# The last softmax row tile of a two-layer graph kernel, made in two halves of 1024 columns

## The diff under test

For the last row tile (15) alone, the exp, the cast to `p_hi`, the subtraction to `p_lo` and the two transposes are each made as two operations on 1024 columns, in the order exp, cast, exp, cast on ScalarE. Each exp leaves its own row sum and VectorE adds the two. SyncE issues hi and lo of half 0, then hi and lo of half 1, behind the same wait for the product of tile 13. TensorE waits for the two transposes of half 0 ahead of the first 24 matmuls of the product and for those of half 1 ahead of the other 24. The store of tile 13 keeps its place behind the last transpose. The other 15 tiles are as they were.

```diff
--- before.py
+++ after.py
@@ -112,6 +112,7 @@
         top = sb("top", [P, 1])
         exp_bias = sb("exp_bias", [P, 1])
         den = sb("den", [P, 1])
+        den_parts = sb("den_parts", [P, 2])
         den_r = sb("den_r", [P, NT])
         out_t = [sb(f"out_t{i}", [P, D]) for i in range(2)]
         p_hi = [sb(f"p_hi{i}", [P, N], F16) for i in range(2)]
@@ -177,6 +178,11 @@
         top_done = sem("top_done")
         bias_done = sem("bias_done")
         exp_done = sem("exp_done")
+        exp_part_done = sem("exp_part_done")
+        p_hi_part_done = sem("p_hi_part_done")
+        p_lo_part_done = sem("p_lo_part_done")
+        pt_hi_part_loaded = [sem(f"pt_hi_part_loaded{i}") for i in range(2)]
+        pt_lo_part_loaded = [sem(f"pt_lo_part_loaded{i}") for i in range(2)]
         den_r_done = sem("den_r_done")
         p_hi_done = sem("p_hi_done")
         p_lo_done = sem("p_lo_done")
@@ -267,6 +273,14 @@
                 sp.wait_ge(p_lo_done, t + 1)
                 sp.dma_start_transpose(t_lo[b][:, :, :], p_lo[b][:, :]).then_inc(pt_lo_loaded[b], 16)
 
+            def turn_last_prob(h):
+
+                hs, js = slice(h * HALF, (h + 1) * HALF), slice(h * NT // 2, (h + 1) * NT // 2)
+                sp.wait_ge(p_hi_part_done, h + 1)
+                sp.dma_start_transpose(t_hi[1][:, js, :], p_hi[1][:, hs]).then_inc(pt_hi_part_loaded[h], 16)
+                sp.wait_ge(p_lo_part_done, h + 1)
+                sp.dma_start_transpose(t_lo[1][:, js, :], p_lo[1][:, hs]).then_inc(pt_lo_part_loaded[h], 16)
+
             for b in range(2):
                 load_adj2(b, b, first=True)
             for t in range(2):
@@ -276,10 +290,12 @@
                 load_adj2(t + 2, t % 2)
                 turn_prob(t, t % 2)
                 store_out(t - 2, t % 2)
-            for t in range(NT - 2, NT):
-                turn_prob(t, t % 2)
-                store_out(t - 2, t % 2)
-            for t in range(NT - 2, NT):
+            turn_prob(NT - 2, 0)
+            store_out(NT - 4, 0)
+            sp.wait_ge(prod_done, 2 * NT - 2)
+            for h in range(2):
+                turn_last_prob(h)
+            for t in range(NT - 3, NT):
                 store_out(t, t % 2)
             for b in range(2):
                 sp.wait_ge(out_stored[b], 16 * (NT // 2))
@@ -528,8 +544,13 @@
             with pe.Fori(2, NT - 1, 2) as t:
                 for b in range(2):
                     layer2_step(t + b, b)
-            for b in range(2):
-                prob_product(NT - 2 + b, b)
+            prob_product(NT - 2, 0)
+            pe.wait_ge(z_done, 2 * NT - 2)
+            for g in range(NG):
+                if g % 2 == 0:
+                    pe.wait_ge(pt_hi_part_loaded[g // 2], 16)
+                    pe.wait_ge(pt_lo_part_loaded[g // 2], 16)
+                product_group(1, g, v_split)
 
 
         @block.scalar
@@ -681,7 +702,24 @@
                 for b in range(2):
                     layer2_step(t + b, b)
             layer2_step(NT - 2, 0, y=False)
-            layer2_step(NT - 1, 1, y=False)
+
+            def last_exp(h):
+                hs = slice(h * HALF, (h + 1) * HALF)
+                nc.scalar.activation(prob[1][:, hs], score[:, hs], ACT.Exp, scale=2.0, bias=exp_bias[:, :],
+                                     accum_out=den_parts[:, h:h + 1]).then_inc(exp_part_done, 1)
+
+            def last_hi(h):
+                hs = slice(h * HALF, (h + 1) * HALF)
+                act.wait_ge(exp_part_done, h + 1)
+                nc.scalar.copy(p_hi[1][:, hs], prob[1][:, hs]).then_inc(p_hi_part_done, 1)
+
+            act.wait_ge(p_lo_done, NT - 2)
+            act.wait_ge(bias_done, NT)
+            last_exp(0)
+            act.wait_ge(pt_hi_loaded[1], turned_count(NT - 3, 1))
+            last_hi(0)
+            last_exp(1)
+            last_hi(1)
 
 
         @block.vector
@@ -968,8 +1006,15 @@
                 for b in range(2):
                     layer2_step(t + b, 1 - b)
             layer2_step(NT - 1, 1, y=False)
+            dve.wait_ge(pt_lo_loaded[1], turned_count(NT - 3, 1))
+            for h in range(2):
+                hs = slice(h * HALF, (h + 1) * HALF)
+                dve.wait_ge(p_hi_part_done, h + 1)
+                nc.vector.tensor_tensor(p_lo[1][:, hs], prob[1][:, hs], p_hi[1][:, hs],
+                                        ALU.subtract).then_inc(p_lo_part_done, 1)
+            dve.wait_ge(exp_part_done, 2)
+            nc.vector.tensor_tensor(den[:, :], den_parts[:, 0:1], den_parts[:, 1:2], ALU.add).then_inc(exp_done, 1)
             row_sum(NT - 1)
-            prob_lo(NT - 1, 1)
             for t in range(NT - 3, NT):
                 attend(t, t % 2)
                 out_tile(t, t % 2)
```

## The program it belongs to

```python
def _L0_gnn_ref(cur, incidence_m):
    mask = incidence_m > 0
    head = mask.astype(incidence_m.dtype)
    head = head / jnp.maximum(jnp.sqrt(jnp.sum(head * head, axis=-1, keepdims=True)), 1e-12)
    inc = incidence_m + head
    return (inc @ cur) / jnp.sum(inc, axis=-1, keepdims=True)

def _L1_gnn_ref(x, spatial_encoding, edge_encoding, Wq, bq, Wk, bk, Wv, bv):
    q = x @ Wq.T + bq
    k = x @ Wk.T + bk
    v = x @ Wv.T + bv
    a = q @ k.T / jnp.sqrt(256) + spatial_encoding + edge_encoding
    return jax.nn.softmax(a, axis=-1) @ v

x = _layernorm(x + _L0_gnn_ref(x, adj))
x = _layernorm(x + _L1_gnn_ref(x, adj, adj, Wq, bq, Wk, bk, Wv, bv))
```

## The kernel as it stood

| | |
|---|---|
| time, median of 3 runs | 339.28 us (337.61, 339.28, 339.47) |
| the profiled execution: its own time, its span | 337.65 us, 335.8 us |
| mean granted clock of TensorE in it | 0.997 of full speed |
| busy: PE, DVE, ACT, POOL | 93%, 73%, 54%, 15% |
| last residual (`z`) starts, last `out_t` ends, span ends | 331.03, 333.60, 335.8 us |

### Profiler output for the unedited kernel

How to read it: one execution, slowest core, us unless ns; L and a number is a source line. 1 busy time by engine, 2 the same in 40 slices (tenths; PEclk the granted TensorE clock), 3 DMA queues, 4 the chain that set the end, 5 groups by cost and what they waited for, 6 DMA issues and landing times.

```text
span 335.8 us, 7247 instructions
## 1 busy us (share of the span) xinstructions
PE 313.1 (93%) x2524; PEld 242.6 (72%) x2524; DVE 245.5 (73%) x564; ACT 180.6 (54%) x258; POOL 50.1 (15%) x90
## 2 busy tenths in 40 slices
PE   0799998999999999999989999999999999999974
PEld 0588787999998988998537766677666776667763
DVE  3899898888888888956567777666876668766561
ACT  1656898888888888543344444442244432344400
POOL 1111225222222222212000000000000000000010
PEclk9999999999999999999999999999999999999998
DMA  6963334333333333300278999897769888693560
GB/s 205 385 271 126 127 125 147 125 121 132 113 122 122 125 125 125 126 0 0 67 192 198 276 232 251 227 245 185 224 193 245 218 209 209 192 245 86 141 143 31
DMA packets 77136, 55.65 MB, mean 166 GB/s; under 512 B 67776, under 2 KB 72768, under 8 KB 73280
## 3 DMA queue, kind: packets, MB, share of 16 engines
q1 hardware_dynamic: 77120, 55.45, 57.2%
HBM read 36.57 MB, written 2.10 MB: 115 GB/s over the span
## 4 chain that ended last, share of the span: by engine, by line
issue 52%; PE 33%; DVE 6%; DMA 3%; ACT 2%; SPq 1%; POOL 1%; POOLq 0%; DVEq 0%; ACTq 0%
PE ps_o L385 20%; PE ps_s L378 7%; DMA adj_s<-in_adj 3%; PE ps_t L412 3%; PE ps_t L419 2%; DVE inc L697 2%; DVE x_split L775 1%; ACT mask L547 1%; DVE t_lo L707 1%; DVE inc L793 1%; PE ps_t L397 1%; POOL rstd L310 1%; ACT t_hi L553 1%; ACT sign L541 1%; DVE mask L782 0%
## 5 line engine op out<-in xcount | busy, mean ns | idle before, releaser
L385 PE MATMUL ps_o<-v_split,t_hi 128*128 128x256 f16 x512 | 84.7, 273 | 2.1 <-DMA t_lo<-p_lo 2.0
L385 PE MATMUL ps_o<-x_split,t_hi 128*128 128x256 f16 x480 | 81.7, 273 | 0.2 <-DVE t_lo L707 0.2
L385 PE MATMUL ps_o<-v_split,t_lo 128*128 128x256 f16 x256 | 69.8, 273 | 0.0
L385 PE MATMUL ps_o<-x_split,t_lo 128*128 128x256 f16 x240 | 65.4, 273 | 0.0
L385 PEld LDWEIGHTS ps_o<-v_split,t_hi 128*128 128x128 f16 x512 | 50.0, 98 | 11.3 <-DVE z L715 2.3
L707 DVE TENSOR_TENSOR t_lo<-ps_s,t_hi 128x512 f16<-128x512 f32 x64 | 43.3, 685 | 16.5 <-ACT t_hi L553 16.5
L385 PEld LDWEIGHTS ps_o<-x_split,t_hi 128*128 128x128 f16 x480 | 46.3, 98 | 6.1 <-DVE t_lo L707 0.8
L310 POOL TENSOR_TENSOR rstd<-var_eps,minus_half 128x1 f32<-128x1 f32 x32 | 20.3, 634 | 198.2 <-DVE var_eps L722 198.2
L495 PE MATMUL ps_s<-xt_hi,yt_hi 128*128 128x512 f16 x128 | 48.5, 379 | 1.4 <-DVE chunk_max L889 1.4
L495 PE MATMUL ps_s<-xt_lo,yt_hi 128*128 128x512 f16 x128 | 48.5, 379 | 0.0
L495 PE MATMUL ps_s<-xt_hi,yt_lo 128*128 128x512 f16 x128 | 48.5, 379 | 0.0
(11 more groups left out here) (90 smaller groups left out, 431.9 us busy)
## 6 DMA issues: line engine op xcount, KB each, us to landing
adj_s<-in_adj SPq DMA_DIRECT2D x30, 1024.0 KB, 5.5
adj_s<-in_adj SPq DMA_DIRECT2D x4, 512.0 KB, 6.7
xs<-in_x SPq DMA_DIRECT2D x4, 512.0 KB, 8.1
out<-out_t SPq DMA_DIRECT2D x16, 128.0 KB, 2.4
wq_s<-in_wq SPq DMA_DIRECT2D x1, 256.0 KB, 5.6
wk_s<-in_wk SPq DMA_DIRECT2D x1, 256.0 KB, 5.6
wv_s<-in_wv_t SPq DMA_DIRECT2D x1, 256.0 KB, 9.8
t_hi<-p_hi SPq DMA_TRANSPOSE x16, 3.7
```

Of the source, the lines that this page charges most:

```text
L385: last = nc.tensor.matmul(ps_o[b][:, 0:D], left[:, j, :], right[:, j, c:c + D], start=(j == 0 and a == 0), stop=(j == NT - 1 and a == 2))
```

## On the chip

The kernel needs nearly the same time, 0.44% less.

| | before | changed |
|---|---|---|
| time, median of 15 runs | 337.64 us (337.44 to 339.47) | 336.54 us (336.04 to 337.81) |
| ratio, 95% interval | | 0.9956 (0.9938 to 0.9974) |
| profiled execution: own time, span | 337.65, 335.8 us | 337.61, 335.7 us |
| last `z` starts, last `out_t` ends | 331.03, 333.60 us | 330.95, 333.51 us |

The change makes the kernel 0.44% faster. The ratio is 1.5 us of 337.64, as far apart as the means (338.27 and 336.77 us); the medians lie 1.1 us apart. Six of the fifteen times of the kernel before lie between 339.07 and 339.47 us, the others between 337.44 and 337.72. One thing is needed to read the profile: the 15 times of the changed kernel fall in two groups, ten from 336.04 to 336.71 and five from 337.51 to 337.81 us, and this profiled execution is of the slower group. The first experiment supplies a trace of the other group.

A forecast was written before the change was run, and what follows sets the result against it. The prediction took TensorE's 2.03 us wait for tile 15's low transpose as the removable time, with the last products then back to back. Closing it sums to 2.0 us (0.6%), giving 337.2 us, range 335.5 to 338.5.

The forecast's parts named there:

- the band to which it gave 0.34: Whole kernel: a time within 0.5% of the kernel before, chance 0.34, against 0.60 for faster and 0.06 for slower.
- the 2.0 us: End of the second stage: the predicted gain, 0.6%, from closing TensorE's pause; no more possible with products back to back.
- the pause of 2.03 us ahead of the last product: TensorE idle from 323.47 to 325.50 us until tile 15's low transpose lands; predicted to close with halves.
- up to the last row tile nothing changes: Everything ahead of tile 15: claimed unchanged, so that only the end of the second stage counts.
- the landing of the halves: Tile 15's half transposes: likely both in time for TensorE, free at 323.47 us and reaching half 1 near 326.2.
- at half that cost: Likely case: half transposes at half a whole one's cost, landing near 321.5 and 324 us, both in time.
- bad case: Each half holds the queue 1.6 us and lands 3.7 us after issue: 323.4 and 326.6 us, about 0.4 us lost.

The follow-up runs named there:

- The first experiment: The changed kernel run again with no edit, beside its variants on the same chip: 336.25 us, ratio 0.9955 (0.9940 to 0.9970) to the kernel before.

## Review

### Why the prediction was right in direction and mechanism, and which steps missed

The forecast was 337.2 us, a gain of 2.0, with 0.60 for faster by over 0.5%. The kernel came out faster by 0.44% (336.54 against 337.64 us, ratio 0.9956, 0.9938 to 0.9974), which falls in the band to which it gave 0.34, not the one it held likeliest. The measured time lay inside the range given, 335.5 to 338.5, but that is in part luck of the base: the 2.0 us were taken off 339.28, the median of three times of which two lay near 339.4. From the median of fifteen, 337.64 us, the same sum gives 335.6, and the kernel took 0.9 us more than that. Direction and mechanism held; the size was about 1.5 us by the ratio instead of 2.0.

**Main cause of the gain: the separate wait.** The forecast said that the pause of 2.03 us ahead of the last product would close, as the first 24 matmuls need only half 0. It did: in an undisturbed execution of the changed kernel (336.16 us) TensorE ran through, with no pause at all behind 300 us. With the same halves but one joint wait for all four transposes, TensorE stood 2.24 us and the kernel took 338.56 us at the least and 339.98 in the median. Making halves by itself brought nothing here: with the joint wait the last one landed at 326.36 us, 2.1 us after TensorE had come free, where the last whole transpose of the kernel before had landed at 325.36 us, 1.9 us after. The gain is the overlap of 24 matmuls with that landing.

**The step that failed: "up to the last row tile nothing changes".** The operations were indeed the same, but not their addresses. The change declares a small tensor `den_parts` ahead of `p_hi` and `p_lo`, the sources of all transposes, and so puts these 32 bytes further, off the multiples of 256 bytes on which they had lain. Every transpose of the second layer became slower: a 256-byte packet took 22 ns instead of 18, a whole transpose landed in 4.3 us instead of 3.7. From the head of the second layer to the exp of tile 15 the four kernels with the shift needed 143.83 to 143.96 us, the three without it 143.18 to 143.39, so the shift costs 0.6 us between the means. Moving that one declaration behind `p_lo` brought back 18 ns, 3.7 us and a way of 143.18 us. Between a profiled execution of the kernel before (337.65 us) and an undisturbed one of the changed kernel (336.16) the start of the last product moved from 325.50 to 324.05 us, 1.45 us earlier: closing the pause gives 2.19 us from start to start (2.03 of it idle), and everything ahead of it came 0.74 us later. Of these 0.74 us, 0.44 arose between the head of the second layer and the exp of tile 15; 0.27 was there already at that head, where seven executions differ by up to 0.57 us whatever their addresses. Where that part comes from stays open. The Trainium skill ("DMA: Bandwidth & Descriptors", How a descriptor splits into AXI transactions) says that a transaction must start at a multiple of 256 bytes, so that for a descriptor which does not start there the first one begins at the multiple below it. Worked out from this, as an estimate, a piece of 256 bytes that starts 32 bytes further touches two such blocks instead of one; the trace agrees in direction, with 22 ns against 18.

**The term that was mis-sized: the landing of the halves.** The forecast had them near 321.5 and 324 us "at half that cost", and 323.4 and 326.6 in its bad case. The issue of a half transpose held the queue for 1.23 to 1.34 us, against 1.57 to 1.60 for a whole one in the kernel before, and the four followed each other every 1.3 to 1.4 us. The first of them went at 319.0 us and not at 318.1, since the product of tile 13, for which it waits, ended later too. In the undisturbed execution half 0 was there at 323.7 and half 1 at 326.25 us, the bad case. TensorE reached half 1 at 326.67: the slack was not 2 us but about 0.4.

**What used up that slack.** TensorE's next 16 KB of instructions come over the same DMA engines. In one execution of the changed kernel (337.61 us) that packet went at 325.40 us, while the last half transpose was under way. 22 packets took 1.3 to 1.5 us instead of 0.02, the half landed after 4.65 us instead of 3.20, and TensorE stood 0.99 us in the middle of the product. In the execution of 336.16 us the packet went at 327.31 us and nothing was late. That the packet is the cause was tried on the kernel before: 31 idle instructions at the start of TensorE's program, which put the packet onto its last transpose, made that land in 4.6 us instead of 3.7 and the pause 2.88 us instead of 2.03. And with the low part of half 1 used last, 16 matmuls later, that half landed 5.0 us after its issue, with the packet at 326.13 us, and TensorE did not pause, as it needed the half only 0.4 us after it had come; that execution took 336.28 us, and none of seven took over 336.58, while of 27 of the changed kernel eight took over 337.1. Why the packet goes at 325.4 in one execution and at 327.3 in another stays open. In the kernel before it went at 326.6 us, with its transposes all landed.

**Taking the shift away did not pay.** With the declaration moved, the way through the second layer was 0.6 us shorter in the trace, but the kernel took 336.44 us, no less than with the shift. The last product started only 0.36 us earlier than in the undisturbed execution, the instruction packet went at 324.50 us, again onto the last half, which landed after 4.3 us, and TensorE stood 0.60 us. That this happens in every execution is not shown: it was seen in one trace, and the seven times, all between 336.34 and 336.62, fit it. So the 0.6 us of the shift is shown in the traces and not in the time of the kernel.

**What stays open.** 22 of the 63 times of the kernel before lie between 339.07 and 339.56 us, some 1.6 us above the others, and none of these was profiled. A fall of the granted clock after the pause of 2.03 us would cost just that: it was seen in two other kernels after pauses of 2.24 and 2.88 us, and cost 1.7 us. The mean granted clock of the whole execution fits this but does not decide it: where it was recorded, the 16 slower executions have 0.987 to 0.994, the 32 others 0.993 to 0.998. If so, the change also spares the kernel this; that was argued, not shown. The gain does not rest on it: between the faster groups alone, with medians of 337.68 and 336.17 us, it is 1.5 us too.

### What to carry to other kernels

Where a last product waits for a whole transposed operand, split the wait and not only the operand: what pays is the work that can start on the first half, and a half transpose still holds its queue for some 1.3 us, so the halves come hardly earlier. When a change adds a tensor, compare the addresses of all the tensors declared behind it, and declare small ones last. And leave slack of 1 to 2 us where an engine waits for a DMA near its end: a packet of instructions may stand in its way.

### What the runs showed of the hardware

- A DMA transpose whose source lies 32 bytes off a multiple of 256 bytes: 22 ns a packet instead of 18, 4.3 us to land instead of 3.7. In the same stretches of a transpose the DMA view shows about 215 GB/s instead of 289.
- One 16 KB packet of instructions among the 256-byte packets of a transpose delayed its landing by 0.9 us for a whole one (4.6 instead of 3.7; the one ahead of it took 5.2) and by 1.4 us or more for a half (4.65 and 4.97 us instead of 3.20 in an undisturbed execution). In the second of these, 15 of the 16 completions had come in time and one came 1.55 us behind them.
- The granted clock fell from 2.4 to 1.2 GHz after TensorE had stood 2.24 us in one kernel and 2.88 us in another, both behind a long busy stretch; the product behind it took 7.07 us instead of 5.4. After 2.03 us in the profiled execution of the kernel before it stayed at 2.4 GHz.
- Satisfied wait instructions are not free on TensorE's queue: 125 of them moved the first matmul by 5.3 us.
